# Cross attention on eight cores: paired key copies, second query copies on another queue, the first maxima through another tile, two sums of weights earlier

## The chip, the cores and the metric

One Trainium2 chip, all 8 cores, one launch. Each core computes its own 512 rows of the output and does not speak to the others. The metric is the device time in microseconds (us) of the slowest core. Before the change three runs took 385.74, 386.26 and 386.3 us; their median, 386.26 us, is the time that counts.

## The reference

A cross attention with grouped heads, in float32, with projections, a residual and a layer norm:

```python
q = hidden_state @ Wq + bq          # 32 query heads of 32 dimensions
k = encoder_hidden_state @ Wk + bk  # 8 key heads, each shared by 4 query heads
v = encoder_hidden_state @ Wv + bv
scores = einsum('bkgld,bksd->bkgls', q, k) * scale + mask
attn = softmax(scores)
out = einsum('bkgls,bksd->bkgld', attn, v) @ Wo + bo
x = out + hidden_state
return (x - mean(x)) * rsqrt(var(x) + 1e-6) * gamma + beta
```

Four batches of 1024 rows and 1024 keys, width 1024. A core has one half of one batch's rows (512) and all 1024 keys of that batch. The mask of this input is zero, which the kernel finds out at run time: a flag selects the branch without mask additions.

## The kernel before, in words

Every operand of the large products is split into a high and a low part, and three products of the parts are summed. For the scores the parts are stacked along the 128 partitions: `k_stack` holds high, low and high part of a key head, 32 partitions each, and `q_stack` high, high and low part of the queries, so that one matmul over 96 rows gives all three products. Two further rows of `q_stack` hold minus the row maximum, high and low part, against rows of ones in `k_stack`. The exponentials can then be taken straight from the score matmul.

The work goes over 8 groups x (key heads), each with 4 query heads. A group has two kinds of scores. "Row scores" (L411, 16 pieces r per group, each two matmuls into the tile `sc_q[r % 2]`) have queries on the partitions; VectorE takes their row maxima (L818). "Key scores" (L464) have keys on the partitions; ScalarE takes their exponentials (L669), and the value matmuls (L475) and sums of weights (L488) follow. The row scores of a group run ahead of its key scores: those of group 0 and the first of group 1 stand between the matmuls of the value projection (L436), the next ones behind quarters of the projection of the third query part (`q_terms(2, ...)`, L374).

When a group's 16 maxima are there, TensorE turns them (L419) into a psum bank, ScalarE reads the high part out (L651), VectorE the low part (L825), and two transfers store them in `q_stack` (L309). For group 0 that bank is `misc`, the second half of `out_misc`, which the third query projection also writes; so that projection waits for `max_ready` (L366). For the other groups the bank is in `sc_q[1]`.

The order is written out by hand in one program for each engine, with semaphores between them. Five names matter here. `stack_k` (L287) issues the transfers from the key projection into `k_stack`, three for each group, from the queue of SyncE (SP). `stack_q` (L295) issues the 12 transfers of one query part, 8 high and 4 low, also from SP's queue. `split_wq(2)` is ScalarE's part (L596) and VectorE's part (L768) of splitting the weights of the third query projection; ScalarE's part overwrites the place of the projected keys, so it waits for all copies of the keys (`k_loaded`). VectorE's part stands in its queue between the maxima of rows 11 and 12 of group 0. `V_ROWS` and `Q2_ROWS` say how many row scores stand where; `sum_keys` places the sums of weights of the group before (L530 to L547).

## Time and profile before

| | |
|---|---|
| runs, us | 385.74, 386.26, 386.3 |
| the profiled execution: time / span of its slowest core, us | 388.15 / 386.4 |
| spans of the eight cores, us | 380.3 to 386.4 |
| PE busy | 360.9 us, 93% |
| VectorE (DVE) busy | 297.0 us, 77% |
| GpSimd (POOL) busy | 224.2 us, 58% |
| ScalarE (ACT) busy | 196.4 us, 51% |
| DMA queue of SP | 34.42 MB, 30.5% of 16 engines |

The span of a core is from its first to its last instruction; the time of the execution is 1.75 us longer than the longest span. The profiled core is core 6, the slowest. PE is TensorE's matmuls. The granted clock of TensorE is given as a share of 2.4 GHz: 1.00 is that, 0.5 is 1.2 GHz, and values between are means over a stretch.

### The profile page before, as it was taken

What the parts mean: (1) busy time and instruction counts of PE and PEld (TensorE: products, weight loads), DVE (VectorE), ACT (ScalarE), POOL (GpSimd) and SP (SyncE); (2) the same over time, 40 slices, a digit from 0 to 9 for tenths busy, and PEclk for the clock granted to TensorE, in tenths of its full rate; (3) what the DMA queues carried; (4) which work ended last, traced back from release to release, by engine and by line L of the source; (5) the groups of instructions that cost most, each with busy time, mean ns of one, the idle gap of its engine ahead of it and who ended that gap; (6) DMA issues with size and microseconds to landing.
All of it is one profiled execution on the core that took longest, in us unless ns stands there. A gap on an engine that the chain in (4) does not pass through costs nothing.

```text
span 386.4 us, 5135 instructions; the slowest of 8 cores (380.3 to 386.4 us)
## 1 busy us (share of the span) xinstructions
PE 360.9 (93%) x1826; PEld 221.5 (57%) x1826; DVE 297.0 (77%) x432; ACT 196.4 (51%) x356; POOL 224.2 (58%) x93
## 2 busy tenths in 40 slices
PE   2999999878989999999999999999899999999992
PEld 2868999655546546544654653654444343478881
DVE  2685589754867996998899799797797547994974
ACT  4666421103665665666666556556575796521000
POOL 0000700000599799799799979979968949960000
PEclk9999999869999999999999999999899999999997
DMA  6999698400130040032013003002495230000121
GB/s 191 281 296 313 191 233 199 117 3 2 35 104 0 4 134 2 3 75 64 1 37 102 0 6 79 2 2 68 113 293 209 71 150 0 2 0 2 55 109 54
DMA packets 16173, 34.78 MB, mean 90 GB/s; under 512 B 3472, under 2 KB 5008, under 8 KB 15888
## 3 DMA queue, kind: packets, MB, share of 16 engines
q1 hardware_dynamic: 16144, 34.42, 30.5%
q8 instruction: 14, 0.23, 0.3%
q14 instruction: 15, 0.12, 0.1%
HBM read 22.75 MB, written 2.10 MB: 64 GB/s over the span
## 4 chain that ended last, share of the span: by engine, by line
PE 58%; SPq 15%; DVE 15%; issue 6%; DMA 4%; ACT 1%; DVEq 0%
PE sc_k L464 12%; PE sc_q L411 12%; PE out_misc L475 11%; PE out_misc L374 8%; SPq L303 8%; DVE junk L818 5%; SPq L293 4%; PE sc_q L555 3%; DMA x_raw<-xT 3%; PE out_misc L555 3%; PE sc_k L555 3%; PE sc_q L389 2%; DMA q_stack<-q_out_lo 2%; DVE wo_hi L868 1%; PE out_misc L488 1%
## 5 line engine op out<-in xcount | busy, mean ns | idle before, releaser
L742 POOL TENSOR_TENSOR probs<-probs 128x1024 f32<-128x1024 f32 x84 | 204.8, 2458 | 79.5 <-PE out_misc L475 63.1
L818 DVE CUSTOM_DVE_ANT_0 junk<-sc_q,mask_q 128x1024 bf16<-128x1024 f32 x122 | 145.3, 1219 | 40.8 <-PE sc_q L411 38.0
L669 ACT ACTIVATE probs<-sc_k 128x512 f32<-128x512 f32 x236 | 128.4, 597 | 85.9 <-PE sc_k L464 85.5
L411 PE MATMUL sc_q<-k_stack,q_stack 96*128 96x512 f32 x256 | 79.7, 413 | 6.7 <-DMA q_stack<-q_out_lo 2.9
L464 PE MATMUL sc_k<-q_stack,k_stack 98*128 98x512 f32 x236 | 84.7, 435 | 1.0 <-ACT probs L669 1.0
L464 PEld LDWEIGHTS sc_k<-q_stack,k_stack 98*128 98x128 f32 x236 | 40.1, 190 | 61.7 <-ACT probs L669 54.9
L475 PE MATMUL out_misc<-probs,v_sb 128*32 128x512 f32 x512 | 68.8, 609 | 0.1
L411 PEld LDWEIGHTS sc_q<-k_stack,q_stack 96*128 96x128 f32 x256 | 47.3, 196 | 22.9 <-DVE row_max L818 7.3
L735 POOL MEMSET k_stack<- 2x8192 f32 x1 | 6.9, 6933 | 40.4 <-DVE wv_lo L796 40.4
L859 DVE TENSOR_TENSOR probs<-probs 128x1024 f32<-128x1024 f32 x14 | 25.0, 1822 | 5.0 <-PE out_misc L475 5.0
L475 PEld LDWEIGHTS out_misc<-probs,v_sb 128*32 128x32 f32 x512 | 10.1, 108 | 20.2 <-issue 19.7
L374 PE MATMUL out_misc<-x_hi,wq_hi 128*128 128x512 f32 x48 | 19.5, 405 | 1.8 <-DVE neg_max_t L825 1.8
L389 PE MATMUL sc_q<-ctx_hi,wk_hi 128*128 128x512 f32 x32 | 13.5, 421 | 7.3 <-ACT ctx_hi L620 7.3
L374 PE MATMUL out_misc<-x_lo,wq_hi 128*128 128x512 f32 x48 | 19.4, 405 | 0.0
L374 PE MATMUL out_misc<-x_hi,wq_lo 128*128 128x512 f32 x48 | 19.4, 404 | 0.0
L768 DVE TENSOR_TENSOR wq_lo<-wq_raw,wq_hi 128x1024 fp32r<-128x1024 f32 x8 | 16.6, 2072 | 2.1 <-ACT wq_hi L596 2.0
L596 ACT ACTIVATE wq_hi<-wq_raw 128x1024 fp32r<-128x1024 f32 x8 | 8.5, 1060 | 17.6 <-DMA k_stack<-k_out_hi 15.6
L729 ACT ACTIVATE std<-mv,eps 128x1 f32<-128x1 f32 x4 | 1.2, 296 | 31.2 <-DVE mv L968 31.2
L790 DVE TENSOR_TENSOR ctx_lo<-ctx_raw,ctx_hi 128x512 fp32r<-128x512 f32 x16 | 10.8, 691 | 6.5 <-ACT ctx_hi L620 6.5
L555 PE MATMUL sc_q<-over_probs,k_stack 128*128 128x512 f32 x60 | 14.1, 392 | 0.3 <-DVE over_probs L875 0.3
L620 ACT ACTIVATE ctx_hi<-ctx_raw 128x512 fp32r<-128x512 f32 x16 | 10.1, 632 | 7.3 <-DMA ctx_raw<-ctxT 6.9
L389 PE MATMUL sc_q<-ctx_hi,wk_lo 128*128 128x512 f32 x32 | 13.2, 412 | 0.0
(113 smaller groups left out, 469.8 us busy)
## 6 DMA issues: line engine op xcount, KB each, us to landing
ctx_raw<-ctxT SPq DMA_DIRECT2D x16, 256.0 KB, 9.0
wq_raw<-wq SPq DMA_DIRECT2D x8, 512.0 KB, 3.7
q_stack<-q_out_hi SPq DMA_DIRECT2D x64, 64.0 KB, 2.0
wo_raw<-wo SPq DMA_DIRECT2D x8, 512.0 KB, 9.5
x_raw<-xT SPq DMA_DIRECT2D x4, 512.0 KB, 10.0
mask_q<-mask SPq DMA_DIRECT2D x4, 512.0 KB, 12.1
q_stack<-q_out_lo SPq DMA_DIRECT2D x32, 64.0 KB, 2.0
k_stack<-k_out_hi SPq DMA_DIRECT2D x16, 128.0 KB, 3.4
```

The costliest lines, as they stand in the source:

```text
L303: sp.dma_start(f32(q_stack[m % 3][row * D:(row + 1) * D, h]), f32(part[h * D:(h + 1) * D])).then_inc(q_loaded[m % 3], 16)
L374: last = nc.tensor.matmul(q_bank(m), (wq_hi, wq_lo)[w][wq_slot(m)][:, k], a[:, k], start=n == 0, stop=n == len(terms) - 1)
L389: nc.tensor.matmul(bank[2 * m + f], w[:, k, m * P:(m + 1) * P], ctx_hi[:, k, keys], start=k == 0 and n == 0, stop=False)
L411: last = nc.tensor.matmul(sc_q[r % 2][:, f * CH:(f + 1) * CH], q_stack[x % 3][0:R3, h, t * P:(t + 1) * P], k_stack[0:R3, x, f * CH:(f + 1) ...
L464: nc.tensor.matmul(k_bank(x, s, h), k_stack[0:R, x, s * P:(s + 1) * P], q_stack[x % 3][0:R, h], start=True, stop=True).then_inc(k_scored, 1)
L475: last = nc.tensor.matmul(out_ps[h * D:(h + 1) * D], v_sb[:, s, x * D:(x + 1) * D], probs[:, s, h], start=s == 0, stop=s == ST - 1, tile_p ...
L555: last = nc.tensor.matmul(tiles[t][:, cols], o_split[:, g, a, rows], (wo_first, wo_second)[w][g][:, cols], start=g == 0 and i == 0, stop=g ...
L669: nc.scalar.activation(probs[:, s, h], k_bank(x, s, h), ACT.Exp).then_inc(exp_done, 1)
L742: nc.gpsimd.tensor_tensor(flat(to)[:, cols], flat(tile)[:, cols], flat(to)[:, cols], ALU.add).then_inc(key_added, 1)
L768: nc.vector.tensor_tensor(wq_lo[wq_slot(m)][:], wq_raw[:], f32(wq_hi[wq_slot(m)][:]), ALU.subtract).then_inc(wq_lo_done, 1)
L818: nc.vector.tensor_tensor_reduce(out=(early_junk if early and r % 2 else junk[r % 2])[:], in0=sc_q[r % 2][:], in1=mask_q[:, t], scale=1.0, ...
L859: nc.vector.tensor_tensor(flat(ST - 1)[:, cols], flat(ST - 2)[:, cols], flat(ST - 1)[:, cols], ALU.add).then_inc(pair_added, 1)
```

## The change

Four edits. (1) `stack_k` copies groups in pairs (1 and 5, 2 and 6, 3 and 7), one transfer for a part of both; groups 0 and 4 stay alone, so 15 transfers take the place of 24. The load of the last mask rows moves ahead of the pairs. (2) The 12 copies of the second query part are issued from ScalarE's queue, behind the projection's high part, and no longer from SP behind the keys. `stack_q` of the other parts waits for the low part only ahead of its low copies, and `store_max` stores the high maxima ahead of the low ones. (3) The first maxima are turned into `sc_q[1]` like all others, one value matmul later; VectorE's low part comes ahead of the maximum of row 1 of group 1, the third query projection no longer waits for it, and row 1 of group 1 does. (4) The sums of weights of group 5 stand directly behind the value matmuls, ahead of two key scores and two row scores.

```diff
-        K_SETS = ((0, 1), (1, 4), (4, 6), (6, 8))
+        K_SETS = ((0,), (1, 5), (2, 6), (3, 7), (4,))
...
             def stack_k(i):
-                first, end = K_SETS[i]
-                for g in range(first, end):
-                    at = g * D % P
-                    for row, part in enumerate((k_out_hi, k_out_lo, k_out_hi)):
-                        sp.dma_start(f32(k_stack[row * D:(row + 1) * D, g]), f32(part[at:at + D, g * D // P])).then_inc(k_loaded[i], 16)
+                first, halves = K_SETS[i][0], len(K_SETS[i])
+                at, m = first * D % P, first * D // P
+                for row, part in enumerate((k_out_hi, k_out_lo, k_out_hi)):
+                    to = k_stack[row * D:(row + 1) * D, first:first + 4 * halves - 3:4]
+                    sp.dma_start(f32(to), f32(part[at:at + D, m:m + halves])).then_inc(k_loaded[i], 16)
             def stack_q(m):
-                sp.wait_ge(q_out2, m + 1)
+                sp.wait_ge(q_out1, m + 1)
...
                 for row, part in enumerate((q_out_hi, q_out_hi, q_out_lo)):
+                    if row == 2:
+                        sp.wait_ge(q_out2, m + 1)
...
             def store_max(x):
-                sp.wait_ge(max_ready, x + 1)
-                for part in range(2):
+                for part, written in enumerate((max_high, max_ready)):
+                    sp.wait_ge(written, x + 1)
...
             stack_k(0)
             load_wq(2)
-            stack_k(1)
             load_mask(3)
             sp.wait_ge(wv_lo_done, 1)
             sp.wait_ge(k_out2, 4)
-            stack_k(2)
-            stack_k(3)
-            stack_q(1)
+            for i in range(1, len(K_SETS)):
+                stack_k(i)
             load_wq(3)
             store_max(0)
...
                     pe.wait_ge(wq_lo_done, m + 1)
-                    if m == 2:
-                        pe.wait_ge(max_ready, 1)
-                    elif m > 2:
+                    if m > 2:
...
-                elif r == 1 and x > 1:
+                elif r == 1 and x > 0:
                     pe.wait_ge(max_ready, x)
...
-                nc.tensor.transpose(max_bank(x)[0:MAX_WIDE, 0:P], row_max[:, start:start + MAX_WIDE], ident[:]).then_inc(max_turned, 1)
+                nc.tensor.transpose(sc_q[1][0:MAX_WIDE, 0:P], row_max[:, start:start + MAX_WIDE], ident[:]).then_inc(max_turned, 1)
...
-                    if n % CT == CT - 1:
-                        score_rows("v", t, n // CT)
-                    if t == ST - 1 and n == 2 * CT - 1:
-                        pe.wait_ge(v_added, 6)
+                    if t == ST - 1 and n == 2 * CT:
                         pe.wait_ge(consts_set, 2)
                         pe.wait_ge(consts_in, 48)
                         turn_max(0)
+                    if n % CT == CT - 1:
+                        score_rows("v", t, n // CT)
+                    if t == ST - 1 and n == len(terms) - 1:
+                        pe.wait_ge(v_added, 6)
...
-                    if x > 0 and len(SUMS_AT[x - 1]) == 1 and s == SUMS_AT[x - 1][0]:
-                        sum_keys(x - 1, 0)
+                    if x > 0:
+                        for n, at_s in enumerate(SUMS_AT[x - 1]):
+                            if at_s == s:
+                                sum_keys(x - 1, n)
...
             q_out(1)
+            for row, (part, written) in enumerate(((q_out_hi, q_out1), (q_out_hi, q_out1), (q_out_lo, q_out2))):
+                act.wait_ge(written, 2)
+                for h in range(HEADS):
+                    act.dma_start(f32(q_stack[1][row * D:(row + 1) * D, h]), f32(part[h * D:(h + 1) * D])).then_inc(q_loaded[1], 16)
             sum_mask(1)
...
                 nc.vector.tensor_tensor(v_sb[:, t], v_bank(t), bv_r[:], ALU.add).then_inc(v_added, 1)
+                if t == ST - 1:
+                    low_max(0)
                 rows("v", t, 2)
...
-            low_max(0)
```

SP's queue before, from the first copies of the keys on; `q_stack_61` is the second query part's tile, `32x1024` one group:

```order
L293 DMA k_stack<-k_out_lo 32x1024
L293 DMA k_stack<-k_out_hi 32x1024
L265 DMA wq_raw<-wq 128x1024
L293 DMA k_stack<-k_out_hi 32x1024
...
L293 DMA k_stack<-k_out_lo 32x1024
L293 DMA k_stack<-k_out_hi 32x1024
L303 DMA q_stack_61<-q_out_hi 32x512 x8
L303 DMA q_stack_61<-q_out_lo 32x512 x4
L265 DMA wq_raw<-wq 128x1024
L309 DMA q_stack_60<-neg_max_t 1x16x128 x2
```

The same place of SP's queue now (`32x2x1024` is a pair of groups):

```order
L289 DMA k_stack<-k_out_hi 32x1024
L261 DMA wq_raw<-wq 128x1024
L311 DMA mask_q<-mask 128x1024
L289 DMA k_stack<-k_out_hi 32x2x1024
L289 DMA k_stack<-k_out_lo 32x2x1024
...
L289 DMA k_stack<-k_out_hi 32x1024
L261 DMA wq_raw<-wq 128x1024
L307 DMA q_stack_60<-neg_max_t 1x16x128 x2
```

The copies of the second query part are gone from here, and the mask's last load stands ahead of the pairs. ScalarE now, behind the key projection's high part:

```order
L621 ACTIVATE k_out_hi<-sc_q,bks_c 128x512 x4
L629 ACTIVATE mask_junk,mask_abs<-mask_q 128x512 x2
L596 ACTIVATE q_out_hi<-sc_k,bq_c 128x512
L637 DMA q_stack_61<-q_out_hi 32x512 x8
L637 DMA q_stack_61<-q_out_lo 32x512 x4
L629 ACTIVATE mask_junk,mask_abs<-mask_q 128x512 x4
L588 ACTIVATE wq_hi_83<-wq_raw 128x1024
```

The twelve query copies came in on ScalarE ahead of four sums over the mask, and no longer wait behind the keys' copies.

PE before, at the end of the value projection (`sc_k<-wv...` are value matmuls, `ident,row_max` is the turn of the maxima, `x_hi,wq_hi_83` begins the third query projection):

```order
L411 MATMUL sc_q<-k_stack,q_stack_61 128x512 x2
L419 MATMUL out_misc<-ident,row_max 80x128
L448 MATMUL out_misc<-mask_abs,ones 32x8
L436 MATMUL sc_k<-wv_lo,ctx_hi 128x256
...
L436 MATMUL sc_k<-wv_hi,ctx_lo 128x256
L411 MATMUL sc_q<-k_stack,q_stack_61 128x512 x2
L374 MATMUL out_misc<-x_hi,wq_hi_83 128x512
```

PE now, at the same place:

```order
L404 MATMUL sc_q<-k_stack,q_stack_61 128x512 x2
L429 MATMUL sc_k<-wv_lo,ctx_hi 128x256
L412 MATMUL sc_q<-ident,row_max 80x128
L429 MATMUL sc_k<-wv_hi,ctx_lo 128x256
...
L429 MATMUL sc_k<-wv_hi,ctx_lo 128x256
L404 MATMUL sc_q<-k_stack,q_stack_61 128x512 x2
L442 MATMUL out_misc<-mask_abs,ones 32x8
L368 MATMUL out_misc<-x_hi,wq_hi_83 128x512
```

The turn moved behind one value matmul and writes `sc_q`; the small mask matmul moved behind row 1 of group 1.

PE before, in group 6 (`probs,ones` are the sums of weights):

```order
L475 MATMUL out_misc<-probs,v_sb 32x512 x4
L464 MATMUL sc_k<-q_stack_60,k_stack 128x512 x2
L411 MATMUL sc_q<-k_stack,q_stack_61 128x512 x4
L488 MATMUL out_misc<-probs,ones 32x512 x4
L464 MATMUL sc_k<-q_stack_60,k_stack 128x512 x2
L475 MATMUL out_misc<-probs,v_sb 32x512 x4
L419 MATMUL sc_q<-ident,row_max 80x128
```

PE now, at the same place:

```order
L469 MATMUL out_misc<-probs,v_sb 32x512 x4
L482 MATMUL out_misc<-probs,ones 32x512 x4
L458 MATMUL sc_k<-q_stack_60,k_stack 128x512 x2
L404 MATMUL sc_q<-k_stack,q_stack_61 128x512 x4
L458 MATMUL sc_k<-q_stack_60,k_stack 128x512 x2
L469 MATMUL out_misc<-probs,v_sb 32x512 x4
L412 MATMUL sc_q<-ident,row_max 80x128
```

The last four row scores' matmuls ahead of the turn now stand behind the sums. This happens twice, at steps 3 and 4 of group 6; in group 7 the order of PE is as it was.

## Rows read from the trace of the kernel before

**Rows 1.** Spans and mean granted clock of three cores.
```profile
core 0: 381.9 us, clock 0.996
core 5: 381.7 us, clock 0.990
core 6: 386.4 us, clock 0.977
```

**Rows 2.** Windows (us, PE busy (count), clock, DMA share, GB/s): core 6 three, core 0 one.
```profile
75.00:80.00 5.00, 3.95 (x15) 0.66 0.24 90
80.00:85.00 5.00, 3.67 (x11) 0.69 0.03 7
265.00:300.00 35.00, 33.76 (x165) 0.95 0.60 185
...
75.00:80.00 5.00, 2.96 (x18) 1.00 0.04 15
```

**Rows 3.** Timeline of PE, core 6 (start, us; [idle before <- releaser]).
```profile
74.88 1.05 PE L411 MATMUL sc_q<-k_stack,q_stack 96*128 96x512 f32 x2 [1.76 <-DMA q_stack<-q_out_lo]
...
80.71 0.47 PE L374 MATMUL out_misc<-x_hi,wq_hi 128*128 128x512 f32 x1 [1.76 <-DVE neg_max_t L825]
...
89.55 0.63 PE L464 MATMUL sc_k<-q_stack,k_stack 98*128 98x512 f32 x2
```

**Rows 4.** Timeline of PE, core 0.
```profile
71.78 0.73 PE L411 MATMUL sc_q<-k_stack,q_stack 96*128 96x512 f32 x2 [1.38 <-DVE row_max L818]
...
75.63 0.28 PE L419 MATMUL out_misc<-ident,row_max 128*80 128x128 f32 x1 [0.28 <-DVE row_max L818]
...
79.43 0.47 PE L374 MATMUL out_misc<-x_hi,wq_hi 128*128 128x512 f32 x1 [1.76 <-DVE neg_max_t L825]
...
85.89 0.63 PE L464 MATMUL sc_k<-q_stack,k_stack 98*128 98x512 f32 x2
```

**Rows 5.** Timeline of DVE, core 0.
```profile
69.35 1.23 DVE L768 TENSOR_TENSOR wq_lo<-wq_raw,wq_hi 128x1024 fp32r<-128x1024 f32 x1 [1.27 <-ACT wq_hi L596]
...
77.24 0.42 DVE L895 TENSOR_TENSOR v_sb<-sc_k,bv_r 128x256 f32<-128x256 f32 x1 [0.47 <-PE sc_k L436]
...
79.01 0.27 DVE L825 SCALAR_TENSOR_TENSOR neg_max_t<-out_misc,neg_max_t 16x128 fp32r<-16x128 f32 x1
```

**Rows 6.** Timeline of ACT: core 6, then core 0.
```profile
66.48 1.06 ACT L596 ACTIVATE wq_hi<-wq_raw 128x1024 fp32r<-128x1024 f32 x1 [15.56 <-DMA k_stack<-k_out_hi]
...
68.26 1.06 ACT L596 ACTIVATE wq_hi<-wq_raw 128x1024 fp32r<-128x1024 f32 x1 [17.12 <-DMA k_stack<-k_out_hi]
```

**Rows 7.** Timeline of SP's queue, core 6 (us of issuing).
```profile
64.67 6.22 SPq L303 DMA_DIRECT2D q_stack<-q_out_hi  x8
...
101.96 5.77 SPq L303 DMA_DIRECT2D q_stack<-q_out_hi  x8
```

**Rows 8.** Windows of core 6: busy of five engines, clock, DMA share, GB/s.
```profile
50.00:52.00 2.00, 2.00 (x15) 1.83 (x14) 1.23 (x2) 0.90 (x4) 0.00 (x0) 1.00 0.97 318
...
48.00:66.00 18.00, 18.00 (x130) 16.91 (x129) 15.68 (x29) 2.77 (x8) 0.00 (x0) 1.00 0.93 225
```

**Rows 9.** Timelines: ACT of core 6; PE of core 6; PE of core 0.
```profile
98.28 0.69 ACT L604 ACTIVATE q_out_hi<-out_misc,bq_c 128x512 fp32r<-128x512 f32 x1 [1.00 <-PE out_misc L374]
...
111.76 0.50 PE L411 MATMUL sc_q<-k_stack,q_stack 96*128 96x512 f32 x1 [0.93 <-DMA q_stack<-q_out_lo]
...
108.33 1.20 PE L411 MATMUL sc_q<-k_stack,q_stack 96*128 96x512 f32 x4 [1.15 <-DMA q_stack<-q_out_lo]
```

**Rows 10.** Timelines of core 6 in group 6: PE, DVE, PE, ACT.
```profile
300.14 1.06 PE L488 MATMUL out_misc<-probs,ones 128*32 128x512 f32 x8
...
301.09 1.22 DVE L818 CUSTOM_DVE_ANT_0 junk<-sc_q,mask_q 128x1024 bf16<-128x1024 f32 x1
...
302.80 0.30 PE L419 MATMUL sc_q<-ident,row_max 128*80 128x128 f32 x1
...
305.08 0.60 ACT L680 ACTIVATE k_stack<-out_misc 128x512 fp32r<-128x512 f32 x1 [0.56 <-DVE out_misc L846]
```

More of the change, by code:

```diff
@@ L206, in cross_attention @@
         q_out1, q_out2, k_out1, k_out2, v_added = sem("q_out1"), sem("q_out2"), sem("k_out1"), sem("k_out2"), sem("v_added")
-        k_loaded = sems("k_loaded", 4)
+        k_loaded = sems("k_loaded", 5)
         bks_set, consts_set, ones_set = sem("bks_set"), sem("consts_set"), sem("ones_set")
@@ L226, in cross_attention @@
         ALL_ROWS = NX * ROWS
-        K_SETS = ((0, 1), (1, 4), (4, 6), (6, 8))
-        K_SET_OF = [i for i, (a, b) in enumerate(K_SETS) for _ in range(a, b)]
+        K_SETS = ((0,), (1, 5), (2, 6), (3, 7), (4,))
+        K_SET_OF = {g: i for i, groups in enumerate(K_SETS) for g in groups}
         sum_parts = lambda x: (ST - 1,) if ADDS[x] > CHAINS[x] else (ST - 1, *range(CHAINS[x] + 1, ST - 2), CHAINS[x])
@@ L242, in wide @@
             return at == start if first else at >= start
-        def max_bank(x):
-            return misc if x == 0 else sc_q[1]
         def scaled(x):
@@ L402, in score_q @@
                     pe.wait_ge(q_loaded[x % 3], ring(x, 3, 192))
-                    first, end = K_SETS[K_SET_OF[x]]
-                    pe.wait_ge(k_loaded[K_SET_OF[x]], 48 * (end - first))
+                    pe.wait_ge(k_loaded[K_SET_OF[x]], 48)
                     if x == 0:
                         pe.wait_ge(k_out2, 4)
-                elif r == 1 and x > 1:
+                elif r == 1 and x > 0:
                     pe.wait_ge(max_ready, x)
@@ L543, in _ @@
                         score_q(ahead_x, r)
-                    if x > 0 and len(SUMS_AT[x - 1]) > 1:
-                        for n, at_s in enumerate(SUMS_AT[x - 1]):
-                            if at_s == s:
-                                sum_keys(x - 1, n)
                     for ahead_x, r in rows[2:]:
@@ L591, in split_wq @@
                 elif m == 2:
-                    for i, (first, end) in enumerate(K_SETS):
-                        act.wait_ge(k_loaded[i], 48 * (end - first))
+                    for loaded in k_loaded:
+                        act.wait_ge(loaded, 48)
                 else:
@@ L650, in read_max @@
                     act.wait_ge(nm_loaded[(x - 2) % 3], ring(x - 2, 3, 32))
-                nc.scalar.activation(neg_max_t[max_rows(x), 0], max_bank(x)[max_rows(x), 0:P], ACT.Copy, scale=-1.0).then_inc(max_high, 1)
+                nc.scalar.activation(neg_max_t[max_rows(x), 0], sc_q[1][max_rows(x), 0:P], ACT.Copy, scale=-1.0).then_inc(max_high, 1)
             def load_mask(n):
@@ L812, in maximum @@
                 if (x, r) == (0, EARLY_ROWS + 1):
-                    for i in range(2):
-                        dve.wait_ge(k_loaded[i], 48 * (K_SETS[i][1] - K_SETS[i][0]))
+                    for i in range(4):
+                        dve.wait_ge(k_loaded[i], 48)
                 if x >= 2 and r == 0:
@@ L824, in low_max @@
                 dve.wait_ge(max_high, x + 1)
-                nc.vector.scalar_tensor_tensor(neg_max_t[max_rows(x), 1], max_bank(x)[max_rows(x), 0:P], -1.0,
+                nc.vector.scalar_tensor_tensor(neg_max_t[max_rows(x), 1], sc_q[1][max_rows(x), 0:P], -1.0,
                                                f32(neg_max_t[max_rows(x), 0]), ALU.mult, ALU.subtract).then_inc(max_ready, 1)
```

## The prediction, as it was put on record

> **What bounds the kernel now.** I read the spans of the cores first, since the slowest of eight is what counts [rows 1]. Core 6 ends at 386.4 us, cores 0 and 5 at 381.9 and 381.7, at mean clocks of 0.977, 0.996 and 0.990. So part of the time is a clock that the slow core did not get. The windows show where [rows 2]: core 6 has 0.66 and 0.69 between 75 and 85 us, while core 0 holds 1.00 with PE no busier.
>
> The timeline of PE of core 6 gives the reason in that stretch [rows 3]. PE waits 1.76 us for the second query part, begins its row scores of group 1 at 74.88, waits 1.76 us more for the low part of the first maxima (80.71), and comes to the first key score at 89.55. Behind the two waits the clock is at its lower level.
>
> On core 0 the same stretch looks otherwise [rows 4]. PE waits 1.38 us at 71.78 and 0.28 us at 75.63 for row maxima, 1.76 us at 79.43 for the low part, and reaches the key scores at 85.89. The maxima are late because VectorE sat 1.27 us at 69.35 for ScalarE's half of `split_wq(2)` [rows 5], and ScalarE had waited 17.12 us for the last copy of the keys, until 68.26; on core 6 until 66.48 [rows 6]. So here the copies of the keys set the end, and not the query copies.
>
> The rest of the kernel is PE's, 93% busy, with two places that the change touches: PE waits for the third query part at 111.76 on core 6 and 108.33 on core 0 [rows 9], and the sums of weights in group 6 [rows 10].
>
> **The change part by part.**
>
> *The first maxima.* Worked out on core 0 with all that comes before unchanged. The turn must wait for row 15's maximum, so it stays at 75.63. Seven value matmuls follow instead of the small mask matmul and eight; the eight ended so that VectorE's last value sum began at 77.24 [rows 5]. I let it begin at 77.0 and take 0.34 until the next instruction; the low part then stands at 77.34 and not at 79.01, because the maximum of row 1 no longer comes first. From the low part's start to PE's release was 79.43 - 79.01 = 0.42, so row 1 of group 1 begins at 77.76. Its two matmuls take some 0.5 (0.73 with their fill at 71.78), the mask matmul 0.2, and the query projection begins at 78.45 instead of 79.43. From there to the first key score are 6.46 us as before [rows 4], since each of the row maxima in between is still ready in time by the same distances or better: 84.91 against 85.89, a gain of 1.0 us. PE still waits, 0.9 us for the low part ahead of row 1; that is late next.
>
> On core 6 the path from `split_wq(2)` is the same, and the wait for the query copies goes, so the key scores come at 66.48 + (84.91 - 68.26) = 83.1 instead of 89.55, if the clock stays up: a gain of 6.4 us. Most of it is the clock.
>
> *The copies.* This is the term that decides. The query copies no longer queue behind 64.67 [rows 7]; they are issued from 48 us on, when ScalarE has nothing else that anybody waits for before 66 us (four sums over the mask, needed only by the mask matmul). But `split_wq(2)` waits for all keys, and the queries now travel ahead of them. Both bounds come from the DMA windows [rows 8]. Above: 12 copies of 64 KB are 0.79 MB, which at the 225 GB/s of 48 to 66 us take 3.5 us; the engines were idle for 7% of these 18 us, 1.3 us, and that is all that can be won back; so the last key comes up to 2.2 us later. Below: between 50 and 52 us the engines moved 318 GB/s with key copies beside loads over all partitions. If query copies fit beside key copies as those loads did, they cost nothing, the 1.3 us of idle time are used, and the keys come 1.3 us earlier; the nine issues that are saved (about 0.7 us each, 8 take 5.77 or 6.22 in [rows 7]) could give more, but PE's waits for maxima on core 0 are 1.38 + 0.28 us [rows 4], so no more than 1.7 us can come of it there, and on core 6 nearly nothing. I take +0.5 us, in the middle, as neither row is nearer.
>
> *Third and later query parts.* The high copies of the third part now start when ScalarE has written it, 98.97 instead of 101.96 [rows 7, 9], 3 us earlier, and the low ones end 3 us earlier too. The wait of 0.93 us (core 6) or 1.15 us (core 0) goes. In later groups PE hardly waits for queries, so nothing follows there.
>
> *The sums.* Twice a block of sums (1.06 us with its fill) moves ahead of two key scores and two row scores. PE has the same work and no wait goes. But the last row score of group 7 is finished later by one block of sums, so its maximum ends about 1.0 us later; that maximum ended at 301.09 + 1.22 = 302.3, and PE's turn at 302.80 had 0.5 us to spare, so it comes 0.5 us later, and so do two exponentials behind it. VectorE's chain to the scaled output, for which ScalarE waited 0.56 us at 305.08 [rows 10], also starts 1.0 us later. ScalarE is busy without a gap of note for the next 12 us, so I count a loss of 0.5 us on every core (bounds 0 and 1.0).
>
> *Sum.* Core 0: 381.9 - 1.0 + 0.5 - 1.15 + 0.5 = 380.8. Core 6: 386.4 - 6.4 + 0.5 - 0.93 + 0.5 = 380.1. So with a full clock the cores come to 380 to 381. Not all will have one: at 265 to 300 us, a stretch that the change hardly touches, core 6 shows 0.95 [rows 2], and so do two other cores; behind the first key score core 6 takes 386.4 - 89.55 = 296.85 us and core 0 296.0, with 0.2 us more of waiting at 108, so it costs about 1.1 us. With such a loss on one of the later cores the slowest ends near 382.0. The profiled execution's time was 1.75 us above its longest span, so the time is 383.8. That is 4.4 us under the profiled 388.15 and 2.5 us (0.6%) under the median 386.26; the profiled execution was itself 1.9 us slower than the median, so part of core 6's clock loss is not in the median.
>
> **The rivals.**
>
> *The keys come late.* The copies share the engines in full, the last key comes 2.2 us later, and VectorE waits for `split_wq(2)` that much longer. On core 0 PE's wait at 71.78 grows to 3.6 us in one piece, twice the length behind which core 6 lost its clock. From `split_wq(2)` to the first key score core 6 takes 23.07 us and core 0 17.63, 5.4 us more, of which 1.76 are the query wait and the rest two spells at 1.2 GHz: 1.8 us each. Core 0 with one such spell: 381.9 - 1.0 + 2.2 - 1.15 + 0.5 + 1.8 = 384.2, and with the loss at 265 us on top 385.3; the times are 386.0 to 387.0, no change. It becomes slower (387.3 and more) when the copies cost the full 3.5 us with no idle time won back. It decides from a delay of about 3 us on. For it: a DMA share of 0.93, and that this path set the end on core 0 already. Against it: the 318 GB/s.
>
> The Trainium skill ("DMA: Bandwidth & Descriptors", "Issuing engines are not separate DMA queues") says that transfers of any issuer run on the same 16 engines and interleave, and that a second issuer saves sequencer time alone. By that rule the delay is the upper bound, 2.2 us, and the time is this rival's 386.0 to 387.0; the share of 0.93 in [rows 8] agrees with it, the 318 GB/s leave room.
>
> *The keys come early.* The saved issues count and the copies fit: no wait for `split_wq(2)`. Core 0: 381.9 - 1.0 - 1.7 - 1.15 + 0.5 = 378.6; the slowest, with one clock loss, near 380, time 381.8.
>
> *The clock falls elsewhere.* The keys are as I take them, but the remaining waits (1.9 us at the row scores on core 0, 0.9 us ahead of row 1, 1.0 us before the second part of the projection) cost a late core its clock once or twice, 1.8 us each: 382.6 to 384.4, time 384.4 to 386.2.
>
> **How the numbers follow.** I give my forecast 0.42, the early keys 0.18, the fallen clock 0.17, the late keys with no change 0.11, and the late keys beyond 3 us or a loss at the sums of 1.0 us on top 0.12. About 0.2% (0.8 us) is what a measurement can tell, so "same" is 385.5 to 387.0. The first two cases are faster, and half of the third: 0.68. "Same" is the other half of the third and the fourth: 0.19. Slower is the last: 0.13. The likeliest case has 382.5 to 385.2; the range reaches to 381.2 and 386.8.
>
> **What would show it.** In the profile after: PE's row 0 of group 1 without a wait for a query copy; the turn right behind one value matmul; a wait of about 0.9 us ahead of row 1 for the low part, and none ahead of the query projection; ScalarE's `split_wq(2)` within 2 us of 66.5 on an undisturbed core, which decides between the first two rivals; the clock at 1.00 from 75 to 90 us on nearly all cores; no wait for the third query part; in group 6 a turn that waits some 0.5 us for a maximum. I am wrong if `split_wq(2)` comes after 69 us on most cores, or if the first key score is not earlier than 85 us on any.

## The result, and the profile after

The changed kernel takes 388.17 us (median of 20 executions), the kernel before 386.39 us beside it: a ratio of 1.006, 95% interval 1.004 to 1.008. It is slower by 0.6%. The forecast was 383.8 us with a range up to 386.8, so it missed in size and in sign. In some executions the cores of a die got a lower clock throughout (up to 425 us); ratios, means and times below leave these out.

| | before | after |
|---|---|---|
| profiled execution: time / span of its slowest core, us | 388.15 / 386.4 | 388.16 / 386.4 |
| spans of the eight cores, us | 380.3 to 386.4 | 383.6 to 386.4 |
| last copy of the keys landed, us, mean of cores (range) | 66.7 (65.5 to 68.2) | 70.7 (69.7 to 71.4) |
| first key score, us, mean of cores (range) | 86.7 (84.9 to 89.5) | 89.3 (87.7 to 90.4) |
| PE busy, us | 360.9 | 358.5 |

The profiled execution of before was one of its slowest. So the comparison of two cores says more: core 0, one of the fast ones of before, against the answer to [rows 1].

```profile
core 0: 385.8 us, clock 0.985
...
core 5: 383.6 us, clock 0.993
```

Core 0 went from 381.9 to 385.8 us, at a mean clock of 0.985 instead of 0.996. ScalarE (first row), VectorE (second) and PE of core 0 after (start, us; duration; [idle before <- releaser]) answer to [rows 4 to 6]:

```profile
70.80 1.06 ACT L588 ACTIVATE wq_hi<-wq_raw 128x1024 fp32r<-128x1024 f32 x1 [4.61 <-DMA k_stack<-k_out_hi]
...
71.89 1.23 DVE L764 TENSOR_TENSOR wq_lo<-wq_raw,wq_hi 128x1024 fp32r<-128x1024 f32 x1 [3.77 <-ACT wq_hi L588]
...
74.31 1.22 PE L404 MATMUL sc_q<-k_stack,q_stack 96*128 96x512 f32 x2 [3.88 <-DVE row_max L814]
...
80.62 0.27 PE L412 MATMUL sc_q<-ident,row_max 128*80 128x128 f32 x1
...
82.65 0.73 PE L404 MATMUL sc_q<-k_stack,q_stack 96*128 96x512 f32 x2 [0.93 <-DVE neg_max_t L821]
...
89.98 0.63 PE L458 MATMUL sc_k<-q_stack,k_stack 98*128 98x512 f32 x2
```

Read it downwards. `split_wq(2)` starts 2.54 us later than before, since the last key lands that much later. VectorE waits 3.77 us for it instead of 1.27, and PE 3.88 us for a maximum instead of 1.38. Behind that wait PE needs 6.31 us to the turn (74.31 to 80.62) instead of 3.85 (71.78 to 75.63), and the windows of core 0 say why (us, busy of PE, PEld, DVE, ACT, POOL with counts, clock, DMA share, GB/s):

```profile
74.00:76.00 2.00, 1.69 (x6) 1.50 (x7) 2.00 (x6) 0.00 (x0) 0.00 (x0) 0.50 0.70 195
76.00:78.00 2.00, 2.00 (x9) 1.81 (x9) 0.96 (x2) 0.00 (x0) 0.00 (x0) 0.50 0.17 68
78.00:80.00 2.00, 2.00 (x10) 1.93 (x9) 1.23 (x2) 0.00 (x0) 0.00 (x0) 0.50 0.00 0
```

The clock is at 0.50, the level of 1.2 GHz, from the end of the wait to 80 us. All eight cores show such a spell, behind waits of 3.3 to 4.9 us: on five it lasts nearly 7 us, on cores 1, 3 and 5, the three that end first, between 3 and 4 us. From the turn on things go as predicted: 9.36 us to the first key score instead of 10.26. So this core's first key score comes 2.53 + 2.46 - 0.90 = 4.09 us later.

### The profile page after: what moved, and what is told of

Read it like the earlier page. It is cut to its first block, busy times and chain, and to the rows that moved or that the text cites. A ratio compares the mean times of both kernels' runs of the same rounds, so it can differ in the third digit from the quotient of the medians.

```text
span 386.4 us, 5127 instructions; the slowest of 8 cores (383.6 to 386.4 us)
## 1 busy us (share of the span) xinstructions
PE 358.5 (93%) x1826; PEld 221.2 (57%) x1826; DVE 298.2 (77%) x432; ACT 196.5 (51%) x356; POOL 226.1 (59%) x93
## 4 chain that ended last, share of the span: by engine, by line
PE 60%; DVE 17%; SPq 9%; issue 7%; DMA 5%; ACT 1%; DVEq 0%; ACTq 0%
PE sc_k L458 13%; PE sc_q L404 13%; PE out_misc L469 11%; PE out_misc L368 8%; DVE junk L814 7%; SPq L289 4%; DMA x_raw<-xT 3%; PE sc_q L547 3%; PE out_misc L547 3%; PE sc_k L547 3%; DMA k_stack<-k_out_hi 2%; SPq L301 2%; PE sc_q L383 2%; DVE wo_hi L864 1%; DVE sums_t L830 1%
## 5 line engine op out<-in xcount | busy, mean ns | idle before, releaser
L404 PE MATMUL sc_q<-k_stack,q_stack 96*128 96x512 f32 x256 | 78.9, 407 | 10.2 <-DVE row_max L814 7.7
L469 PE MATMUL out_misc<-probs,v_sb 128*32 128x512 f32 x512 | 68.2, 604 | 0.1
L404 PEld LDWEIGHTS sc_q<-k_stack,q_stack 96*128 96x128 f32 x256 | 46.0, 192 | 25.9 <-DVE row_max L814 13.1
L855 DVE TENSOR_TENSOR probs<-probs 128x1024 f32<-128x1024 f32 x14 | 26.6, 1931 | 5.0 <-PE out_misc L469 5.0
L786 DVE TENSOR_TENSOR ctx_lo<-ctx_raw,ctx_hi 128x512 fp32r<-128x512 f32 x16 | 10.6, 691 | 8.2 <-ACT ctx_hi L612 8.1
L547 PEld LDWEIGHTS sc_q<-over_probs,k_stack 128*128 128x128 f32 x60 | 11.2, 188 | 3.1 <-DVE over_probs L871 0.8
## 6 DMA issues: line engine op xcount, KB each, us to landing
wo_raw<-wo SPq DMA_DIRECT2D x8, 512.0 KB, 10.3
```

What stands on the lines that cost most here:

```text
L404: last = nc.tensor.matmul(sc_q[r % 2][:, f * CH:(f + 1) * CH], q_stack[x % 3][0:R3, h, t * P:(t + 1) * P], k_stack[0:R3, x, f * CH:(f + 1) ...
L469: last = nc.tensor.matmul(out_ps[h * D:(h + 1) * D], v_sb[:, s, x * D:(x + 1) * D], probs[:, s, h], start=s == 0, stop=s == ST - 1, tile_p ...
L547: last = nc.tensor.matmul(tiles[t][:, cols], o_split[:, g, a, rows], (wo_first, wo_second)[w][g][:, cols], start=g == 0 and i == 0, stop=g ...
L855: nc.vector.tensor_tensor(flat(ST - 1)[:, cols], flat(ST - 2)[:, cols], flat(ST - 1)[:, cols], ALU.add).then_inc(pair_added, 1)
```

## The experiments

The change has five parts that can be done alone: keys in pairs, the second query part on ScalarE's queue, high copies ahead of low ones, the turn, the sums. The table gives, for each kernel, the time (median of the undisturbed executions, their number), the ratio with its interval, the mean span of all undisturbed cores (standard error 0.1 to 0.2 us, 0.4 for "only queries moved"), and of the profiled execution the mean landing of the last key. The mean span of before was 381.6 to 382.0 on the four chips that the experiments ran on.

| kernel | time, us (n) | ratio to before | mean span, us | last key, us |
|---|---|---|---|---|
| changed kernel | 388.2 (18) | 1.006 (1.004 to 1.008) | 384.7 | 70.7 |
| changed, queries behind keys | 385.0 (10) | 0.999 (0.996 to 1.003) | 381.1 | 67.4 |
| before, only queries moved | 391.0 (3) | 1.011 (1.002 to 1.020) | 385.5 | 69.4 |
| before, only pairs | 387.5 (10) | 1.005 (1.001 to 1.008) | 382.5 | 66.6 |
| changed, sums as before | 386.9 (9) | 1.004 (1.002 to 1.007) | 383.5 | 69.7 |
| changed, queries and sums undone | 383.6 (9) | 0.995 (0.991 to 0.999) | 380.1 | 67.0 |
| before, turn alone | 381.5, 382.6 (2) | none | 379.3 | 65.6 |
| changed, small copies beside keys | 385.0 (8) | 0.996 (0.993 to 0.999) | 381.5 | 67.4 |
| before, turn and early high copies | 382.6 (4) | 0.989 (0.985 to 0.994) | 379.3 | 66.4 |
| the same again | 383.0 (5) | 0.995 (0.989 to 1.000) | 379.3 | 66.2 |
| changed, maxima past the wait | 384.8 (4) | 1.000 (0.995 to 1.004) | 381.2 | 69.5 |
| turn, high copies, maxima past the wait | 383.5 (1) | none | 380.2 | 66.4 |
| turn, high copies, mask load ahead | 382.4 (4) | 0.990 (0.987 to 0.993) | 379.2 | 66.9 |

### Queries behind the keys

```diff
             for i in range(1, len(K_SETS)):
                 stack_k(i)
+            stack_q(1)
...
             q_out(1)
-            for row, (part, written) in enumerate(((q_out_hi, q_out1), (q_out_hi, q_out1), (q_out_lo, q_out2))):
-                act.wait_ge(written, 2)
-                for h in range(HEADS):
-                    act.dma_start(f32(q_stack[1][row * D:(row + 1) * D, h]), f32(part[h * D:(h + 1) * D])).then_inc(q_loaded[1], 16)
```

> The changed kernel with one part undone: the second query part is copied from SP's queue again, behind the keys. Theory A (the query copies from ScalarE's queue take the engines' time from the key copies, and the late last key holds split_wq(2), VectorE and PE): the last key lands at 64 to 67 us instead of 69.7 to 71.4, ScalarE's split_wq(2) follows within 0.2 us, PE's wait for a row maximum near 75 shrinks from 4.5 to under 2 us, first key score at 84 to 86 us instead of 87.7 to 90.4, time 382.5 to 384.5, 1.0 to 1.4% under the changed kernel's 388.17. Theory B (the pair copies of 256 KB are late whatever else runs): last key at 69 to 71 us, first key score 88 or later, time 387.5 to 389.

ScalarE and PE of core 1 in this kernel:

```profile
65.98 1.06 ACT L589 ACTIVATE wq_hi<-wq_raw 128x1024 fp32r<-128x1024 f32 x1 [16.27 <-DMA k_stack<-k_out_hi]
...
69.50 0.73 PE L405 MATMUL sc_q<-k_stack,q_stack 96*128 96x512 f32 x2 [0.40 <-DVE row_max L811]
...
82.45 0.62 PE L459 MATMUL sc_k<-q_stack,k_stack 98*128 98x512 f32 x2
```

The keys are back (65.9 to 68.8 us on the eight cores, a little later than expected), PE's wait is 0.40 us here (up to 2.5 us on other cores, where less than 2 was expected), the first key score comes 5 us earlier in the mean (84.3). The mean span falls by 3.6 us. Theory A holds; the time stayed 0.5 us above its range, as the pairs and the sums lose more than I then thought.

### Only the queries moved

```diff
             stack_k(3)
-            stack_q(1)
```

and ScalarE's four lines as in the changed kernel.

> The kernel before with one part done: the second query part is copied from ScalarE's queue, keys group by group as before. Theory A: last key at 68 to 71 us instead of 65.5 to 68.2, PE's wait for row maxima grows to 3 us or more, a spell at half clock on most cores, time 387.5 to 390, ratio 1.003 to 1.009. Theory B: last key at 66 to 68 us, the wait for query copies at the first row of group 1 gone, time 384 to 386.

ScalarE and PE of core 1:

```profile
70.58 1.06 ACT L595 ACTIVATE wq_hi<-wq_raw 128x1024 fp32r<-128x1024 f32 x1 [10.22 <-DMA k_stack<-k_out_hi]
...
74.09 0.74 PE L410 MATMUL sc_q<-k_stack,q_stack 96*128 96x512 f32 x2 [4.05 <-DVE row_max L821]
```

The one part alone does it: last key at 67.7 to 71.1 us, PE's wait 4.05 us on this core (1.8 to 4.7 on the eight), mean span 3.9 us over before, and a time even 1 us above the range of theory A.

### Only the pairs

```diff
-        K_SETS = ((0, 1), (1, 4), (4, 6), (6, 8))
+        K_SETS = ((0,), (1, 5), (2, 6), (3, 7), (4,))
```

and `stack_k` and the place of the mask load as in the changed kernel.

> The kernel before with one part done: keys of two groups in one transfer, the rest as before (mask part 3 is loaded ahead of them, as in the changed kernel). Theory A: last key at 64.5 to 67 us, nine issues fewer, query copies landed by 72 us instead of 72.6 to 74.8, time 384.5 to 386.5, ratio 0.995 to 1.001. Theory B: last key at 69 to 71 us, query copies behind it at 75 or later, first key score 88 or later, time 388 to 391, ratio 1.004 to 1.012.

Theory B falls: the last key lands at 65.3 to 68.0 us, as before, and nine issues fewer bring it no earlier. The query copies behind it land at 71.0 to 72.1 us, as theory A had it. But the time is 1 us above its range. The pairs lose something, which is taken up below.

### Small copies beside the keys

```diff
-                    act.dma_start(f32(q_stack[1][row * D:(row + 1) * D, h]), f32(part[h * D:(h + 1) * D])).then_inc(q_loaded[1], 16)
+                    act.dma_start(f32(q_stack[1][row * D:(row + 1) * D, h, 0:16]), f32(part[h * D:(h + 1) * D, 0:16])).then_inc(q_loaded[1], 16)
```

and SP copies the columns from 16 on behind the keys.

The first runs left two mechanisms: the bytes of the queries ahead of the keys, or two queues that issue at once. In the changed kernel SP's issues beside ScalarE's take up to 2.3 us each on core 0 and not 0.6, so the second looked likely too.

> The changed kernel with the second query part split: ScalarE's queue copies only 16 of the 512 columns of each piece (12 issues at the same place, 3% of the bytes), SP's queue the other 496 columns behind the keys. If the bytes ahead of the keys are what delays them, the last key lands as in the kernel with all queries behind the keys (66 to 68.5 us) and the time is 385 to 386. If two queues issuing at once, or the start of ScalarE's queue, are what delays them, the last key lands at 69 to 71.5 us as in the changed kernel, SP's issues of the pairs take 1.3 to 2 us each again, and the time is 388 to 390.

SP's queue, ScalarE's queue, and ScalarE's `split_wq(2)`, core 1 (duration is that of issuing):

```profile
49.43 2.31 SPq L289 DMA_DIRECT2D k_stack<-k_out_hi  x2
51.78 1.64 SPq L289 DMA_DIRECT2D k_stack<-k_out_lo  x1
...
47.24 8.09 ACTq L639 DMA_DIRECT2D q_stack<-q_out_hi  x8
...
68.01 1.06 ACT L590 ACTIVATE wq_hi<-wq_raw 128x1024 fp32r<-128x1024 f32 x1 [4.23 <-DMA k_stack<-k_out_hi]
```

The issues are slow again, 1.0 to 1.6 us each instead of 0.6, and the last key lands as early as with all queries behind (67.4 us in both means). So the bytes decide, and slow issues cost nothing here: the last one ends 5.2 to 6.6 us before its transfer lands.

Nor is it the second queue that makes SP's issues slow. With "only pairs", where SP issues alone, and with "only queries moved", where ScalarE issues beside single groups, core 1 of each shows:

```profile
52.05 2.27 SPq L293 DMA_DIRECT2D k_stack<-k_out_hi  x2
54.37 2.26 SPq L293 DMA_DIRECT2D k_stack<-k_out_lo  x1
...
49.21 1.22 SPq L293 DMA_DIRECT2D k_stack<-k_out_hi  x2
50.47 0.75 SPq L293 DMA_DIRECT2D k_stack<-k_out_lo  x1
```

In the mean of eight cores an issue of a pair takes 1.1 us, in "only pairs" as in this kernel and in the changed one; an issue of a single group takes 0.66 us in "only queries moved" and 0.64 in before. The slow issues go with the pairs.

What the bytes take stands in the DMA view of the changed kernel, core 0, 48 to 72 us (queue: packets, MB, share of 16 engines; issues: count, KB, us to landing):

```profile
q1 hardware_dynamic: 1262, 4.06, 70.8%
q10 hardware_dynamic: 576, 0.79, 14.6%
...
k_stack<-k_out_hi SPq DMA_DIRECT2D x6, 256.0 KB, 12.2
```

q10 is ScalarE's queue. The 12 copies took 14.6% of 24 us on all 16 engines: 3.5 us, or 225 GB/s.

The Trainium skill ("SBUF — State Buffer", "Door 1: The DMA port swizzle (why `[64,N]` ≈ `[32,N]`)") says that a transfer over 32 partitions reaches half of the memory's ports and tends to 218 GB/s at most. The trace comes near it, 3% above: 225 GB/s for these copies over 32 partitions, by the time that their packets took, against 318 GB/s in the window of [rows 8] that held loads over all partitions.

### Maxima past the wait

```diff
-                if t == 5:
+                if t == 6:
                     split_wq(2)
-EARLY_ROWS = 12
+EARLY_ROWS = 14
...
                 dve.wait_ge(v_projected, t + 1)
+                if t == 6:
+                    dve.wait_ge(q_maxed, EARLY_ROWS)
```

> The changed kernel with one edit beside it: VectorE's half of split_wq(2) moves from behind row 11 to behind row 14, and row 13 writes its unused products to early_junk too, so that rows 12 to 14 no longer stand behind the wait for the last key. Theory: the late keys cost time only because those maxima are queued behind them on VectorE. Then row 15 ends some 4 us after the last key instead of 8.2 to 8.8, PE's wait of 4.5 us before the turn mostly goes, the clock holds, the first key score comes at 83 to 86 us instead of 87.7 to 90.4, the last key still at 69.7 to 71.4; time 383.5 to 385.5. Rival: the late keys also hold something else (the low half of the query weights for the projection behind the turn, or the key loads that row 15 itself waits for), and the first key score stays at 87 or later, time 387 to 388.5.

Undisturbed core 1; ScalarE, VectorE, PE:

```profile
69.73 1.06 ACT L588 ACTIVATE wq_hi<-wq_raw 128x1024 fp32r<-128x1024 f32 x1 [4.62 <-DMA k_stack<-k_out_hi]
...
71.61 1.22 DVE L764 TENSOR_TENSOR wq_lo<-wq_raw,wq_hi 128x1024 fp32r<-128x1024 f32 x1
...
74.12 0.28 PE L412 MATMUL sc_q<-ident,row_max 128*80 128x128 f32 x1 [1.14 <-DVE row_max L814]
...
83.22 0.62 PE L458 MATMUL sc_k<-q_stack,k_stack 98*128 98x512 f32 x2
```

The keys are as late as ever (69.4 to 69.6 us on the four undisturbed cores), VectorE has no wait for `split_wq(2)`, PE's turn waits 1.14 us, the first key score comes at 83.2 to 84.9. The mean span is 3.6 us under the changed kernel's. So nearly all that the late keys cost, they cost through the maxima that stood behind them in VectorE's queue.

### The sums as before

```diff
                     for ahead_x, r in rows[1:2]:
                         score_q(ahead_x, r)
+                    if x > 0 and len(SUMS_AT[x - 1]) > 1:
+                        for n, at_s in enumerate(SUMS_AT[x - 1]):
+                            if at_s == s:
+                                sum_keys(x - 1, n)
```

and these lines no longer stand ahead of the key scores.

> The changed kernel with the sums of weights put back behind the second ahead row. The theory is that moving them costs 0.6 us in group 6 (from the first key score of group 6 to that of group 7 it takes 26.65 us on most cores instead of 25.85 to 26.1) and nothing else: that stretch returns to 26.05, time 387.5, 0.6 us under the changed kernel's 388.17. Rival: the 0.6 us come from another part (earlier query copies, or maxima that were late anyway) and the stretch stays at 26.6, time 388.2.

PE's turn and ScalarE's next reading in group 6: the changed kernel, core 0, which answers to [rows 10]:

```profile
301.81 0.31 PE L412 MATMUL sc_q<-ident,row_max 128*80 128x128 f32 x1 [0.66 <-DVE row_max L814]
...
304.52 0.60 ACT L676 ACTIVATE k_stack<-out_misc 128x512 fp32r<-128x512 f32 x1 [0.98 <-DVE out_misc L842]
```

and with the sums as before, core 2:

```profile
298.46 0.30 PE L412 MATMUL sc_q<-ident,row_max 128*80 128x128 f32 x1
...
300.75 0.60 ACT L678 ACTIVATE k_stack<-out_misc 128x512 fp32r<-128x512 f32 x1 [0.56 <-DVE out_misc L844]
```

On all eight cores the turn waits some 0.65 us for the late maximum and not at all without the move; the group takes 26.07 to 26.13 us instead of 26.63 to 27.25. In mean span the sums cost 1.0 to 1.3 us, more than the 0.65 of this group; part of the difference may be the landing of the keys, which varied by 1 us between these profiles.

### What is left: pairs, turn, high copies

The changed kernel with both edits from above, the queries behind the keys and the sums as before:

> The changed kernel with two parts undone: query copies of the second part on SP's queue behind the keys, sums of weights behind the second ahead row. What is left are the pairs of groups, the turn into the row-score tile and the earlier high copies. Theory A says that these two parts are the whole loss: last key at 66 to 68.5 us, first key score at 83 to 86, from the first key score of group 6 to that of group 7 26.05 us instead of 26.65; 0.6 us under the kernel with only the queries undone, time 384.0 to 384.5 (ratio 0.996 to 0.999). Rival (the pairs lose something too, as the kernel with the pairs alone was 0.5% slower than before): 385.5 to 387, ratio 1.000 to 1.004.

The kernel before with the third edit of the change alone:

```diff
-                nc.tensor.transpose(max_bank(x)[0:MAX_WIDE, 0:P], row_max[:, start:start + MAX_WIDE], ident[:]).then_inc(max_turned, 1)
+                nc.tensor.transpose(sc_q[1][0:MAX_WIDE, 0:P], row_max[:, start:start + MAX_WIDE], ident[:]).then_inc(max_turned, 1)
```

> The kernel before with one part done: the first maxima turned into the row-score tile, with the value matmuls and waits that belong to it. By theory the stretch from the turn to the first key score shrinks from 10.26 to 9.1 us where the clock held, and from 11.5 to 14.0 to 9.1 us where it fell (the wait of 1.7 us ahead of the query projection becomes one of 0.9): mean of the cores' spans 1.5 to 2 us lower, time 383.5 to 384.5, ratio 0.994 to 0.998. Rival: the clock is lost at the next wait all the same, or the query copies (landing at 73 to 75 us as before) set the first row of group 1, and the time is 385 to 386.

That one, and in `stack_q` and `store_max` the high parts ahead of the low ones:

```diff
-                sp.wait_ge(q_out2, m + 1)
+                sp.wait_ge(q_out1, m + 1)
...
+                    if row == 2:
+                        sp.wait_ge(q_out2, m + 1)
```

> The kernel before with two parts done: the turn into the row-score tile, and the high query copies and the high maxima stored ahead of the low ones. Keys group by group, queries behind them on SP's queue, sums as before. Against the kernel with the turn alone the wait for the third query part goes (from the first key score to the first row of group 2 21.15 us instead of 21.6 to 22.4), but VectorE is behind in the next two groups, so from the first key score of group 0 to that of group 2 only 0.2 us are gained (64.35 instead of 64.55): time 0.2 us under the turn alone, 383.3 to 384.3, and the best so far if the pairs cost something. Rival: the whole 0.9 to 1.1 us of that wait are gained.

Without queries and sums the change is faster than before by 0.5%, a little more than expected. The turn alone gives 2.4 us of mean span, more than expected. On before, five of eight cores needed 11.5 to 14.0 us from the turn to the first key score, the others 10.3. With the turn every core has 9.1 to 9.4 in nine profiles; in the two with the maxima past the wait three cores have 10.6. So the clock is hardly lost there, behind a wait of 0.7 to 0.9 us and not 1.8.

The high copies do what they should and gain nothing. PE at group 0's first key score, group 2's first row and group 2's first key score, with the turn alone (core 2):

```profile
83.47 0.63 PE L459 MATMUL sc_k<-q_stack,k_stack 98*128 98x512 f32 x2
...
105.94 1.21 PE L405 MATMUL sc_q<-k_stack,q_stack 96*128 96x512 f32 x4 [1.16 <-DMA q_stack<-q_out_lo]
...
148.26 0.63 PE L459 MATMUL sc_k<-q_stack,k_stack 98*128 98x512 f32 x2
```

and with the high copies as well (core 5):

```profile
83.85 0.63 PE L461 MATMUL sc_k<-q_stack,k_stack 98*128 98x512 f32 x2
...
104.99 1.12 PE L407 MATMUL sc_q<-k_stack,q_stack 96*128 96x512 f32 x4
...
148.21 0.63 PE L461 MATMUL sc_k<-q_stack,k_stack 98*128 98x512 f32 x2
```

The wait of 1.16 us is gone, yet from the first row to the last it is 64.36 instead of 64.79 us (64.36 and 64.56 in the means of eight cores), so most of it comes back. Where, the rows of core 0 show. Of before, GpSimd and VectorE with the first adds of weights:

```profile
97.10 25.07 POOL L742 TENSOR_TENSOR probs<-probs 128x1024 f32<-128x1024 f32 x10 [50.25 <-PE out_misc L475]
...
120.87 3.52 DVE L859 TENSOR_TENSOR probs<-probs 128x1024 f32<-128x1024 f32 x2
```

of after, the same and PE:

```profile
101.14 26.06 POOL L738 TENSOR_TENSOR probs<-probs 128x1024 f32<-128x1024 f32 x10 [53.21 <-PE out_misc L469]
...
123.62 4.67 DVE L855 TENSOR_TENSOR probs<-probs 128x1024 f32<-128x1024 f32 x2
...
130.63 0.73 PE L404 MATMUL sc_q<-k_stack,q_stack 96*128 96x512 f32 x2 [0.41 <-DVE row_max L814]
```

GpSimd's ten adds begin 11.2 us behind the first key score in both kernels and end 36.3 and 37.2 us behind it. In before VectorE's two adds start 1.3 us ahead of that end, in after 3.6 us, since PE and VectorE have come forward and GpSimd has not. VectorE's adds then take 1.15 us longer, and the maxima behind them are late again. The two kernels shown above differ in the same way: with the turn alone VectorE's adds overlap GpSimd's by 1.3 to 2.1 us and GpSimd's last add takes 2.4 us, with the high copies as well by 3.6 us and 3.4 us, on all eight cores of each. That this alone takes the gain back was not tested by an edit.

The Trainium skill ("SBUF — State Buffer", "Who interferes with whom") says that a VectorE instruction with two inputs from this memory and a GpSimd instruction that reads it exclude each other, and the later one waits. The trace agrees: 3.52 us for the two adds with 1.3 us of overlap, 4.67 with 3.6.

### The last kernels

The kernel before with the turn and the high copies, and on top the edit of "maxima past the wait":

> The kernel before with the turn into the row-score tile, the early high copies, and VectorE's split_wq(2) behind row 14. Theory: here VectorE's wait for the last key is 1.3 us and holds PE by 0.3 to 1.7 us before the turn; without it the first key score comes 0.5 to 1.0 us earlier than with the first two edits alone (82.6 to 84.6 there), time 381.6 to 382.3 against 382.6. Rival: value matmuls bound that stretch then, or the query copies behind the keys hold the first row of group 1 (they land at 72.3 to 74.5), and nothing is gained: 382.3 to 383.

Without that edit, again:

> The kernel before with the turn and the early high copies, as run once already, with more rounds and beside the run above: 382.2 to 383.0, ratio 0.986 to 0.993.

The same, with the mask load moved:

```diff
-            stack_k(1)
             load_mask(3)
+            stack_k(1)
```

> The kernel before with the turn and the early high copies (mean span of undisturbed cores 379.3 us) and one part of the pairs' edit beside it: the load of the last mask part moves ahead of the keys of groups 1 to 3, while keys are still copied group by group. With the pairs as a whole that mean was 380.1 us. If the order of the mask load is what the pairs lose, the mean is 379.8 to 380.3 here; if the form of the transfers (256 KB, two groups) is, it is 379.0 to 379.6.

Moving the maxima past the wait gains nothing where the keys are early: the first key score comes at 83.7 us and not 83.4, five of the eight cores now wait 0.3 to 2.4 us for query copies ahead of the turn, and the mean span is 0.9 us longer than that of the kernel beside it. From the first key score of group 2 to that of group 6 seven of its eight cores took 129.1 us and one 127.6; in the kernel beside it three took 129.1. Why more cores lose clock there is open. Turn and high copies ran again at 379.3 us of mean span: this is the version that beats both kernels, with ratios of 0.989 and 0.995 to before.

The order of the mask load costs nothing (379.2), so the pairs' loss of 0.8 us (380.1 against 379.3) lies in the pairs themselves, in their form or their order. Most of it may be the keys: over all profiles with the queries behind them the last key lands at 67.1 us with pairs (four kernels) and at 66.4 with single groups (six), and with the turn the first key score comes at 84.2 us (three) and 83.5 (four). No run tests that further. Some 0.3 us lie in the last microseconds of the kernel, and they are no cost of the pairs as such. The DMA view of the end, with pairs and queries on SP (core 1 of "queries and sums undone", 370 to 382 us; its span ends at 380.1):

```profile
q1 hardware_dynamic: 288, 0.52, 11.7%
q14 instruction: 1, 0.01, 0.3%
```

and with turn and high copies, keys in single groups (core 5, the same window):

```profile
q1 hardware_dynamic: 288, 0.52, 11.6%
```

From the issue of the last two stores to the end it takes 3.5 us or more on every core of the four kernels with the pairs and all or most query bytes on SP ("queries behind the keys", "only pairs", "queries and sums undone", "small copies beside keys"), and 3.2 us on most cores of the others. The 0.3 us stand behind the stores: from SP's last branch to the drain that ends its program the four take 0.42 to 0.43 us on every core, the ten others, the changed kernel among them, 0.12 to 0.14. The packet of instructions shows on 29 of the 32 cores of the four and nowhere else. But it starts 0.3 us or more behind the end of the span, and the three cores without it take as long, so it is a companion and not the cause. SP issues 192 transfers in the four and 180, 189 or 201 in the others; why that should matter is open.

The parts, each measured on top of the others in mean span, are: turn -2.4, high copies 0.0, pairs +0.8, sums +1.0, queries +3.6. That they sum to the change's +3.0 (384.7 - 381.7) is no test, since each is the step from one kernel to the next in a chain that leads from before to the changed kernel. A test is their size in other company: pairs alone +0.9, queries alone +3.9, sums undone in the changed kernel 1.3. With the turn and the high copies these make +3.7, with a standard error of about 0.6.

## Why the prediction was wrong

**The step that failed is the term of the copies.** I took +0.5 us for the last key, from bounds of -1.7 and +2.2. It came 2.5 us later on core 0, 5.0 on core 6, 4.0 in the mean, beyond the upper bound. As such means vary by 1 us between profiles, several tell more: with the queries ahead of the pairs the two kernels have 70.7 and 69.7, with the queries behind three have 67.4, 67.0 and 67.4, so 2.9 us are the query copies'; with keys in single groups it is 2.7 (69.4 against 66.7). Of the rest some 0.7 go with the pairs (67.1 against 66.4). The upper bound began rightly: 0.79 MB at 225 GB/s are 3.5 us, and the queue did take 3.5 us. Then I subtracted 1.3 us of idle time, as if all of it could be won back; by these means it was 0.6 to 0.8. The lower bound rested on a window of 318 GB/s with loads over all partitions, a row of another kind of transfer. The rule of the Trainium skill that I weighed there ("DMA: Bandwidth & Descriptors", "Issuing engines are not separate DMA queues") spoke against the change, and the runs agree with it: the delay of 2.7 to 2.9 us lies above even my upper bound. Nor did the nine saved issues bring anything: with pairs an issue took 1.1 us instead of 0.64, and the last key came no earlier.

**The rival of the late keys is what happened**, in its course: one long wait of PE for maxima (3.6 us forecast, 3.88 measured on core 0), then a spell at 1.2 GHz (1.8 forecast, 2.46 measured on core 0). I let it become "slower" from 3 us of delay on and gave that 0.12.

**The first maxima**: right on core 0 (-1.0 forecast, -0.90 measured from the turn to the first key score, a wait of 0.93 us ahead of row 1 where 0.9 was forecast). As an edit it was undersized: by itself it is worth 2.4 us in the mean, since it also takes away the clock loss that five cores had.

**The third query part**: the wait went, as forecast, but the gain of 1.15 us did not come: 0.39 us on core 0 up to the first key score of group 2 (64.70 us before, 64.31 after), 0.2 in the mean of eight cores. I had counted PE's wait and not asked who is late next; by the traces it was VectorE behind GpSimd's adds.

**The sums**: right in mechanism and nearly in size for the group (0.5 forecast, 0.6 measured on core 0; the turn's wait 0.5 forecast, 0.66 measured). In mean span they cost 1.0 to 1.3 us, at and above my upper bound of 1.0.

**The sum on core 0** was 380.8 and became 385.8. The difference of 5.0 us, term by term: the last key 2.53 + 2.46 instead of 0.5, makes 4.5; the maxima 0.1; the third part 1.15 - 0.39 = 0.8; the sums' stretch 0.2; and -0.6 at the end, where the last store of core 0 took 2.66 us to land in before and 2.05 in after. Of the signs that I named, "`split_wq(2)` after 69 us on most cores" and "first key score not earlier than 85 us" are the ones that came.

## What to carry to other kernels

Before a transfer is moved ahead of others on engines that are over 90% busy, charge its full bytes at the rate that transfers of the same form show in the trace, to whatever waits for the last of those behind it; idle per cents are little credit (here 0.6 to 0.8 of 1.3 us), and another queue or fewer issues did not change it. When a wait is removed, follow the next two consumers: a third engine that is not faster can give the time back. A late input can be cheaper to pass by, with one instruction moved in the queue of the engine that waits, than to bring earlier; where it was hardly late, that gained nothing here.

## What the runs showed of the hardware

- An issue from SP's queue of a copy of two groups (256 KB) took 1.1 us in the mean and up to 2.5, one of a single group (128 KB) 0.65 us, whether or not ScalarE issued copies at the same time. ScalarE's issues of query copies took 1.1 us in the mean beside pairs and 0.74 beside single groups.
- Waits of PE of 3.3 to 4.9 us were followed on eight of eight cores of the changed kernel by a clock of 0.50, for nearly 7 us on five and 3 to 4 us on three. Waits of 1.8 us ahead of the query projection were followed by a lower clock on five of eight cores in before and on two of eight in each of "only queries moved" and "only pairs"; waits of 0.7 to 0.9 us for the same maxima on none of the eight in the kernels with the turn alone or with the high copies.
- Where VectorE's two adds ran beside GpSimd's for 3.6 us, GpSimd's last add took 3.4 us and not 2.4, and VectorE's two took 4.67 us and not 3.52 as with 1.3 us of overlap.
